# Attention and expert layer on one core: the order of the setup, its first loads, its warming products and one group's statistics

**Trace summary.** One profiled execution on the slowest core, in us unless ns is written; L12 is line 12 of the kernel. 1 busy time (PEld: TensorE's weight loads), 2 busy tenths in 40 slices (PEclk: granted clock), 3 DMA queues, 4 the chain that ended last, 5 costly groups with the idle time before them and its releaser, 6 DMA issues.

```text
span 238.4 us, 6269 instructions
## 1 busy us (share of the span) xinstructions
PE 222.3 (93%) x1855; PEld 211.8 (89%) x1855; DVE 183.4 (77%) x437; ACT 130.9 (55%) x361; POOL 148.7 (62%) x165
## 2 busy tenths in 40 slices
PE   7997999999799979899799999999999999999995
PEld 6895889999698969788699999888999999999994
DVE  2799769988988998999966776787566665666784
ACT  2414455765876687456588864444555554555430
POOL 6968444574469868897877355776455433697230
PEclk9999899999999999999999999999999999999999
DMA  4979999999920000001141033111343300000826
GB/s 110 299 142 386 383 279 342 371 378 380 377 71 25 14 22 34 25 11 45 38 95 56 22 83 78 47 44 57 83 104 100 91 21 22 26 23 23 268 75 194
DMA packets 25954, 31.25 MB, mean 131 GB/s; under 512 B 2572, under 2 KB 17328, under 8 KB 25794
## 3 DMA queue, kind: packets, MB, share of 16 engines
q1 hardware_dynamic: 20380, 24.63, 33.2%
q0 software_dynamic: 2432, 4.77, 6.3%
q10 hardware_dynamic: 3110, 1.47, 2.1%
HBM read 16.26 MB, written 14.85 MB: 131 GB/s over the span
## 4 chain that ended last, share of the span: by engine, by line
PE 55%; DVE 16%; POOL 9%; issue 8%; DMA 7%; DVEq 2%; SPq 1%; ACT 1%; POOLq 0%
PE bank L1146 24%; PE bank L1165 12%; PE bank L1018 6%; POOL routed L629 6%; PE bank L1065 4%; DVE qk L1298 4%; DMA x_sb<-in_x_dram 3%; POOL pv L365 2%; DMA pv<-expert_out 2%; PE bank L1130 2%; PE bank L1027 1%; PE bank L1073 1%; DVE pv L365 1%; DVE stats L1242 1%; DMA expert_out<-yo,xs 1%
## 5 line engine op out<-in xcount | busy, mean ns | idle before, releaser
L689 POOL DMA_INDIRECT expert_out<-yo,xs x36 | 38.4, 1066 | 33.4 <-DVE yo L1534 21.0
L365 POOL TENSOR_TENSOR pv<-probs,ctx_sb 128x1408 f32<-128x1408 f32 x14 | 40.1, 2865 | 22.8 <-DVE probs L1349 22.7
L629 POOL DMA_INDIRECT routed<-rows,pos x32 | 36.2, 1131 | 15.6 <-issue 6.7
L1146 PE MATMUL bank<-xsT,g_tile 128*128 128x128 f32 x312 | 42.0, 278 | 1.3 <-DVE g_tile L1516 1.2
L1165 PE MATMUL bank<-w_sb,hid 128*128 x312 | 41.4, 276 | 0.1
L1146 PE MATMUL bank<-xsT,v_tile 128*128 128x128 f32 x312 | 41.2, 275 | 0.0
L1146 PEld LDWEIGHTS bank<-xsT,g_tile 128*128 128x128 f32 x312 | 37.9, 192 | 2.8 <-DVE g_tile L1516 2.5
L1516 DVE TENSOR_TENSOR g_tile<-g_sb,g_scale 128x512 f32 x39 | 27.2, 698 | 16.6 <-issue 9.1
L1165 PEld LDWEIGHTS bank<-w_sb,hid 128*128 128x128 f32 x312 | 38.0, 192 | 0.4 <-issue 0.4
L1146 PEld LDWEIGHTS bank<-xsT,v_tile 128*128 128x128 f32 x312 | 38.0, 192 | 0.0
L1298 DVE TENSOR_TENSOR qk<-bank,ctx_ig 128x2048 f32<-128x2048 f32 x16 | 36.5, 2284 | 1.8 <-ACT ctx_ig L715 1.8
(11 more groups left out here) (197 smaller groups left out, 325.5 us busy)
## 6 DMA issues: line engine op xcount, KB each, us to landing
routed<-pad_rows SPq DMA_DIRECT2D x4, 2080.0 KB, 20.4
xs<-routed SPq DMA_DIRECT2D x39, 65.0 KB, 1.9
g_sb<-in_L_ffn_w_dram SPq DMA_DIRECT2D x1, 2048.0 KB, 11.3
g_scale<-in_L_ffn_s_dram SPq DMA_DIRECT2D x1, 2048.0 KB, 15.9
v_sb<-in_L_ffn_wv_dram SPq DMA_DIRECT2D x1, 2048.0 KB, 28.2
pv<-expert_out SPq DMA_DIRECT2D x3, 512.0 KB, 4.8
x_sb<-in_x_dram SPq DMA_DIRECT2D x4, 256.0 KB, 6.3
ctx_sb<-in_ctx_dram SPq DMA_DIRECT2D x4, 256.0 KB, 6.7
```

The source lines that it names most:

```text
L365: return eng.tensor_tensor(pv[:, b, g0:g1, :, :], probs[:, b, :, g0:g1].rearrange("p h g -> p g h").unsqueeze(3).to_broadcast([P, many, H, ...
L629: pool.indirect_dma_start(out=routed[:, :], out_offset=bass.IndirectOffsetOnAxis(ap=pos[:, m % TOP, m // TOP:m // TOP + 1], axis=0), in_=r ...
L689: pool.indirect_dma_start(out=expert_out[:, :], out_offset=bass.IndirectOffsetOnAxis(ap=xs_i[:, t % XB, P:P + 1], axis=0), in_=yo[:, t % X ...
L1146: mm = nc.tensor.matmul(psum[:, n * P:n * P + P], weights[:, c % 2, n * P:n * P + P], xsT[:, c % 2, :], start=True, stop=True)
```

**Old kernel.**

| what | value |
|---|---|
| median of 3 runs | 239.87 us (239.67 to 240.68) |
| profiled execution: its own time, span of its trace | 240.11 us, 238.4 us |
| busy share TensorE, VectorE, ScalarE, GpSimd | 93%, 77%, 55%, 62% |
| statistics of group 0 ready on VectorE | 4.85 us |
| last three tables on GpSimd (`tile_no`, `pad_rows` twice) | 0.67, 0.53, 0.14 us, from 4.77 to 6.25 us |
| first norm on GpSimd (`vtmp` to `shift`) | 6.33 to 8.22 us |
| context of group 0 turned on ScalarE | 8.66 to 9.77 us |
| `q_proj` finished on VectorE | 8.85 us |
| first maximum on VectorE starts | 17.35 us |
| first transposes of the third tile on TensorE | 22.19 to 25.32 us |

**Task.**

```python
x = x + xattn(layernorm(x), ctx, ctx, Wq, bq, Wk, bk, Wv, bv, Wo, bo)
x = x + ffn(layernorm(x), router_w, wv, sv, w, s, w1, s1)

def xattn(Q, K, V, ...):                      # heads of one token attend to each other
    Q_ = Q.reshape(B, L, 16, 8) @ Wq + bq     # K_, V_ alike
    scores = einsum('blhk,blgk->blhg', Q_, K_) / sqrt(64)
    x = einsum('blhg,blgv->blhv', softmax(scores), V_)
    return x.reshape(B, L, 16 * 64) @ Wo + bo

def ffn(x, ...):                              # top 2 of 8 experts
    gate, index = top_k(softmax(x @ router_w), 2)
    y = (x @ (wv * sv)[e]) * gelu(x @ (w * s)[e])
    return sum over the 2 of gate * (y @ (w1 * s1)[e])
```

**Patch.** GpSimd computes the norm of group 0 before the last three tables (`tile_no`, and the two on `pad_rows`), and the norms of groups 1 to 3 behind the spare stores as before. The load of the first context group is issued before three of the small loads. ScalarE turns that context before it normalises tile 0. The runs of identity products shrink from 9, 6 and 4 to 5, 4 and 3. VectorE's `q_proj` waits for the first 5 tables, and the wait for all 17 moves to `projection_parts`. The statistics of group 3 come after the maximum of tile 0.

```diff
-        POOL_SET, EPS_SET = 17, 8
+        POOL_SET, EPS_SET, MASK_SET = 17, 8, 5
...
                 sp.dma_start(x_sb[:, at[0], :], x_t[:, at[0], :]).then_inc(ld_x[0], 16)
+                sp.dma_start(ctx_sb[:, at[0], :], ctx_t[:, at[0], :]).then_inc(ld_ctx[0], 16)
                 for to, frm in SMALL[1::2]:
                     sp.dma_start(to, frm).then_inc(ld_small, 16)
-                sp.dma_start(ctx_sb[:, at[0], :], ctx_t[:, at[0], :]).then_inc(ld_ctx[0], 16)
...
-                built(pool.iota(tile_no[:, :, :], pattern=[[1, TILES], [0, E]], base=0, channel_multiplier=0,
-                                allow_small_or_imprecise_dtypes=True))
-                built(pool.memset(pad_rows[:, :, :], 0.0))
-                built(pool.iota(pad_rows[:, :, P].bitcast(I32), pattern=[[0, G]], base=NOWHERE, channel_multiplier=0))
-                assert steps[0] == POOL_SET
-
-
-                def spare_tile(n):
-                    r0 = E * REGION + n * P
-                    pool.dma_start(routed[r0:r0 + P, :], pad_rows[:, 0, :]).then_inc(spared, 16)
-
-
-                for g in range(NG):
-                    if g == 1:
-                        for n in range(SPARE):
-                            spare_tile(n)
-                        pool.iota(token_rows[:, :], pattern=[[TOP, LAST * P + 1]], base=DONE[-2] * P * TOP, channel_multiplier=0,
-                                  allow_small_or_imprecise_dtypes=True).then_inc(tokens_set, 1)
+                def first_rstd(g):
+
                     at = slice(g * G, g * G + G)
                     pool.wait_ge(ln1_mv, g * G + G)
                     pool.tensor_tensor(vtmp[:, at], mv[:, at, 1], eps[:, at], ALU.add).then_inc(ln1_eps, 1)
@@ -578,6 +562,26 @@
                     pool.tensor_tensor(vtmp[:, at], mv[:, at, 0], rstd[:, at], ALU.mult).then_inc(ln1_centre, 1)
                     pool.wait_ge(ln1_centre, g + 1)
                     pool.tensor_tensor(shift[:, at], ones[:, at], vtmp[:, at], ALU.subtract).then_inc(ln1_shift, 1)
+
+                first_rstd(0)
+                built(pool.iota(tile_no[:, :, :], pattern=[[1, TILES], [0, E]], base=0, channel_multiplier=0,
+                                allow_small_or_imprecise_dtypes=True))
+                built(pool.memset(pad_rows[:, :, :], 0.0))
+                built(pool.iota(pad_rows[:, :, P].bitcast(I32), pattern=[[0, G]], base=NOWHERE, channel_multiplier=0))
+                assert steps[0] == POOL_SET
+
+
+                def spare_tile(n):
+                    r0 = E * REGION + n * P
+                    pool.dma_start(routed[r0:r0 + P, :], pad_rows[:, 0, :]).then_inc(spared, 16)
+
+
+                for n in range(SPARE):
+                    spare_tile(n)
+                pool.iota(token_rows[:, :], pattern=[[TOP, LAST * P + 1]], base=DONE[-2] * P * TOP, channel_multiplier=0,
+                          allow_small_or_imprecise_dtypes=True).then_inc(tokens_set, 1)
+                for g in range(1, NG):
+                    first_rstd(g)
 
                 def second_rstd(n, first=0, end=G, done=None):
 
@@ -736,9 +740,9 @@
                             act.wait_ge(s_psum, t)
                         nc.scalar.copy(scoresT[:, :, :].rearrange("p c t -> p (c t)"),
                                        bank[2][:, 0:2 * P]).then_inc(sT_ready, 1)
-                    for n, turns in enumerate(((-1, 0), (-1, 3), (0, 0), (0, 1))):
+                    for n, turns in enumerate(((-1, 3), (0, 0), (0, 1))):
                         if (g, j) == turns:
-                            turn(n)
+                            turn(n + 1)
 
                     if a := group_at(g, j, LOGITS):
                         turned(a[0])
@@ -889,6 +893,7 @@
                     if a := ffn_tile(i, k, 1, (1,)):
                         gelu(*a[:2])
 
+                turn(0)
                 first_normed(0)
                 for t in STEADY:
                     step(t // G, t % G)
@@ -952,18 +957,18 @@
                         nc.tensor.matmul(at[:, 0:P], ident[:, :], ident[:, :], start=True, stop=True)
 
                 pe.wait_ge(pool_set, 2)
-                keep_warm(9)
+                keep_warm(5)
                 pe.wait_ge(ld_small, 16 * len(SMALL))
                 nc.tensor.transpose(bank[0][0:DK, 0:HD + 1], q9[:, :], ident[0:HD + 1, 0:HD + 1])
                 nc.tensor.transpose(bank[0][0:DK, 16:17 + HD], k9[:, :], ident[0:HD + 1, 0:HD + 1])
                 nc.tensor.transpose(bank[0][:, 32:33 + HD], v9[:, :], ident[0:HD + 1, 0:HD + 1]).then_inc(setup_pe, 1)
 
-                keep_warm(6)
+                keep_warm(4)
                 pe.wait_ge(setup_dve, 1)
                 nc.tensor.matmul(bank[1][:, 0:HD + 1], qT_rep[:, :, :].rearrange("p h i -> p (h i)"), kT[:, :],
                                  start=True, stop=True)
                 nc.tensor.matmul(bank[1][:, 16:17 + HD], bq_rep[:, :], kT[:, :], start=True, stop=True).then_inc(setup_pe, 1)
-                keep_warm(4)
+                keep_warm(3)
                 pe.wait_ge(setup_dve, 2)
 
                 def value_product():
@@ -1261,7 +1266,7 @@
                 ins.then_inc(setup_dve, 1)
 
                 dve.wait_ge(setup_pe, 2)
-                dve.wait_ge(pool_set, POOL_SET)
+                dve.wait_ge(pool_set, MASK_SET)
                 small(v.tensor_tensor(q_proj[:, :, :], bank[1][:, 0:HD + 1].unsqueeze(2).to_broadcast([P, HD + 1, H]),
                                       head_mask[:, :].unsqueeze(1).to_broadcast([P, HD + 1, H]), ALU.mult))
                 v.scalar_tensor_tensor(q_proj[:, :, :], bank[1][:, 16:17 + HD].unsqueeze(2).to_broadcast([P, HD + 1, H]),
@@ -1273,6 +1278,7 @@
                 def projection_parts():
 
                     dve.wait_ge(setup_pe, 3)
+                    dve.wait_ge(pool_set, POOL_SET)
                     parts = bank[4][:, 0:HD * (2 * HD + 1)].rearrange("p (c n) -> p c n", c=HD)
                     v.tensor_copy(o_projT[:, :].rearrange("p (c n) -> p c n", c=HD), parts[:, :, 0:2 * HD])
                     v.tensor_copy(out_biasT[:, :], parts[:, :, 2 * HD]).then_inc(setup_dve, 1)
@@ -1303,9 +1309,10 @@
                     if a := tile_at(g, j, 1):
                         if a[0] == 0:
                             projection_parts()
-                            for n in range(2, NG):
-                                statistics(n)
+                            statistics(2)
                         maximum(a[0])
+                        if a[0] == 0:
+                            statistics(3)
                         if a[0] == 1:
                             output_projection()
                     if a := group_at(g, j, PLACES):
```

**Outcome.** Slower: a run takes 0.56% more time than it did.

| what | before | changed |
|---|---|---|
| median of all executions | 240.33 us (30) | 241.44 us (30) |
| ratio, 95% interval | | 1.0056 [1.0036, 1.0076] |
| profiled execution: its own time, span | 240.11 us, 238.4 us | 243.05 us, 241.3 us |
| first, third `qk` on VectorE | 10.58, 19.77 us | 12.37, 21.71 us |
| the same from the end of the second `qk` to the third | 4.70 us | 4.85 us |

The changed kernel is slower by 0.56%; seven of its 33 recorded executions took 244.6 to 245.5 us, longer than any of the kernel before. In the profiled executions the third `qk` comes 1.94 us later, and the last scatter of routed rows still 1.99 us later: what is lost in the setup travels through attention unchanged. The rest of that profiled pair's 2.9 us comes at the first rows of the expert stage, whose load sits in the chain for 3.04 us against 2.21.

A forecast was written before the change was run, and what follows sets the result against it. The prediction took the load of x's second group, VectorE's statistics of it and the first qk as the bounding chain early on; 0.7 + 0.4 = 1.1 us gained at the third qk, mostly kept, gave 238.8 us, range 237.3 to 240.4.

The forecast's parts named there:

- the projection path should be ready by then: In the setup: the projection path would be ready when the first qk starts, near 9.8 us instead of 10.58.
- the strongest way to slower: Setup: 12 identity products instead of 19 idle TensorE, halving its clock; costs 2 us, giving 240.8 us; slower chance 0.12.
- The order of the loads: Load queue: 256 KB leave the front of x's second group, bringing the first qk 0.6 to 0.8 us sooner.
- The statistics of the last group: VectorE: 0.76 + 0.28 us of work move behind the first maximum; the next qk comes 0.3 to 0.5 us sooner.
- The sum: At the third qk: 0.7 + 0.4 = 1.1 us sooner, mostly kept after 26 us.
- The norm's shift: ScalarE's wait for the shift: it can come about 1.5 us sooner with tables moved behind it, but mostly as slack.
- The second dip: TensorE's granted clock of 0.69 and 0.50 from 22 to 26 us stays; if gone, 1.5 to 2 us more gain.

**Why the prediction was wrong.**

**The outcome and its cause.** The changed kernel is 0.56% slower than the one before (241.44 against 240.33 us; ratio 1.0056 [1.0036, 1.0076]), because TensorE runs its setup products at half speed, and on them everything behind waits. With nothing but the runs of identity products set back from 5, 4 and 3 to 9, 6 and 4, the kernel takes 238.62 us against 241.80 of the changed one on the same chip. Behind the small loads (the last of the projection's weights and biases) a pass of an identity product took 0.22 us (8 in 1.78 us) in the changed kernel and 0.118 us (12 in 1.42 us) with those runs set back, a factor of two apart as 1.2 and 2.4 GHz are. The third score product (`qk`) starts at 21.71 us in the one and 19.10 us in the other.

How long the slow stretch lasts varies: the passes quickened near 14 us in the changed kernel's execution of 243.05 us and near 22 us in one of 245.51 us, whose third `qk` starts at 25.54 us. Nine of its 44 executions took 244.6 to 245.9 us; the kernel before has none above 241.3 us in 65.

The Trainium skill, page "TensorE: Matmul & The Clock Gate", section "Part 1: The HAM clock gate", says that the throttled clock is the default state and that activity releases it. The traces agree on the start: in every one of them the first identity products take 0.22 us a pass. With a first run of nine, the passes were quick right behind the small loads in four of six traces and from inside the next run of identity products in the other two (12 in 2.03 and 1.60 us); with a first run of five they were slow there in all four. But that activity releases it is only half of what these four show: the profile counts TensorE busy for all of the 6 us from 8 to 14 us in each, and still the passes quickened only 8 to 16 us behind the small loads. Why they stayed slow for so long is open.

**The step that failed: "the projection path should be ready by then".** The prediction asked only when the norm, the loads and VectorE would be done, and left the products that make `q_proj` out of the chain, as VectorE's wait for x's second group had hidden them. After the change TensorE's products are the chain from 5.86 to 18.8 us: `q_proj` waited 1.45 us for them and the first `qk` 1.43 us. The prediction did name this as the strongest way to slower (TensorE idle before the small loads, its clock halved in the setup, 240.8 us) but gave slower by over 0.5% a chance of 0.12. That TensorE ran the setup at half speed is what happened. That a long wait is what made it slow is not borne out: with a first run of five products it was just as slow behind waits of only 0.28 and 0.37 us, and with one of nine it stayed quick across a wait of 0.72 us. It had never become quick before the small loads, and that went with the length of the first run. Nothing in the trace of before spoke against a slow setup: the passes there were slow until the first run ended at 5.6 us, so a run half as long had to be expected to end before they quickened.

**The order of the loads was counted as a gain and was part of the loss.** The prediction took 0.6 to 0.8 us for it. The second group of x does come sooner (its statistics start at 8.78 us with the identity products set back, and at 9.18 us with the loads' order set back as well), but the first `qk` waits for TensorE there and starts at 10.32 and 10.25 us: no gain at that point. And the three small loads now stand behind 256 KB of context and land 1.3 to 1.4 us later, so with a shorter first run TensorE idles for 1.65 us. With the identity products cut and the loads' order set back, the kernel comes to 0.9999 of the time before, with the cut alone in the kernel before to 1.0002; with the new order and without the cut it is faster (0.9933 and 0.9955). So the loss shows only where both are together. The cut is not free by itself either: five of those twenty executions took 243.3 to 244.0 us, and in the two that were traced the passes were slow until past 20 us. The prediction summed its parts and had no term for what two of them do to each other.

**The statistics of the last group: a size that fits, not isolated.** The prediction took 0.3 to 0.5 us. From the end of the second `qk` to the third it is 4.70 us before and 4.29 us in the changed kernel with the identity products set back: 0.41 us. These two kernels differ in more than the statistics, and the run that set only the statistics back beside them had a dip of the clock in the same stretch, so the term fits but is not shown. In the changed kernel itself it is 4.85 us. The first maximum there waits 0.62 us for TensorE anyway, and the moved statistics then keep the row sums back for 0.52 us after the exponentials are there (20.14 against 20.66 us).

**The sum.** Forecast at the third `qk`: 1.1 us sooner, 0.7 from the loads and 0.4 from the statistics. With the identity products set back it is 0.67 us sooner (19.77 to 19.10), as changed 1.94 us later. The norm's shift came 1.07 us sooner (8.22 to 7.15 us), not the 1.5 us of the prediction, and was slack as it said.

**The second dip.** The prediction expected the dip of TensorE's granted clock from 22 to 26 us to stay; in the profiled execution it did (0.59 and 0.56 at 24 to 28 us). Across executions it became rarer: a mean granted clock of 0.993 or less, the mark of a dip, shows in 54 of 65 recorded executions of the kernel before and in 7 of 44 of the changed one. So part of the setup's loss is paid back, which the medians hide. In the rounds that ran both on one chip, executions without a dip have medians of 238.85 us before (4) and 241.04 us changed (7, its two of 245.5 us and over apart), those with one 240.07 (17) and 243.42 us (2): like with like, the loss is 2.2 to 3.4 us. Why the dip is rarer is open, and the slow setup is not the only thing that goes with it: it shows in 3 of 16 executions with the identity products set back, in 6 of 10 with the loads' order set back as well, in 6 of 10 with the statistics set back instead, and in none of 10 of the kernel before with only the identity products cut.

**What to carry to other kernels.**

Identity products ahead of the first real ones are no filler that can be trimmed by looking at busy shares: find in the trace where a pass goes from 0.22 to 0.12 us (between 4.8 and about 7 us here, with nine products from 1.7 us on), and do not let the run end before that, as the one of five did at 4.2 us. A load moved to the front of a queue moves others back; ask which engine waits for those, and what its idling costs beyond the wait. When a change has several parts, try the pair that touches one engine together and apart before adding up their gains. And look at all executions beside the ratio: a kernel at 1.00 of the time before can have two or three in ten that take 3 us longer.

**What the runs showed of the hardware.**

- The granted clock of the profile reads 1.00 from 8 to 11 us in the changed kernel while its passes take 0.22 us, twice the 0.111 us that they take at 15.85 us. Only durations show the slow start. The Trainium skill, page "TensorE: Matmul & The Clock Gate", section "Seeing it yourself", warns that on trn2 the clock's trace events have been observed to be unreliable and are to be cross-checked; these rows agree.
- The moment at which the passes quicken differs between executions with the same start. In two traces with a first run of nine products, 18 passes took 3.52 and 3.91 us from the same 1.71 us. In two others the quick passes came only in the next run of identity products, after 6 us.
- With a first run of five products the passes stayed slow to about 14 us in one trace and past 20 us in three, although TensorE waited only 0.3 to 1.9 us before the small products and worked on almost without a pause behind them.
- Executions of one kernel fall into kinds: with the identity products and the loads' order set back, 237.9 to 238.3 us at a mean granted clock of 1.00, 240.3 to 240.6 at 0.993 and 242.1 to 242.5 at 0.986. The one profile taken at 0.986, of 241.93 us with only the identity products set back, has two dips. One profile of such a kernel is one draw.
